# Moving mask squares to early self-attention steps and a key-rotation addition from GpSimd to VectorE in a decoder layer

### What does this kernel compute?

```python
kv_c = kv @ W_kvc                              # 256 -> 64
k_rope = _rope(kv_c @ W_kr, lk)                # [x1*cos - x2*sin, x1*sin + x2*cos]
scores = (einsum(q_nope, k_nope) + einsum(q_rope, k_rope)) * scale
qs = seg_id[:, :, None]
good = (k_ids <= qs) & (k_ids >= qs - LOOKBACK)   # LOOKBACK = 8
scores = jnp.where(good[:, None, :, :], scores, NEG)
out = softmax(scores) @ v ...
```

### Which lines change?

The mask's work moves from steps 16 to 47 of self-attention to steps 7 to 15: in each of steps 7 to 14 GpSimd now does both operations of one tile, and VectorE compares that tile one step later. The key-rotation addition of cross-attention moves from GpSimd to VectorE, in the same step ("qc"), behind VectorE's own work for the query; GpSimd's waits for it go too. The columns of the key's rotary weights and of its table change places, so that the DMA moves the upper half of `turned_k` down (and `moved_k` needs 64 partitions instead of 128) and both operands of the addition lie in partitions 0 to 63, its output in 64 to 127.

```diff
--- before.py
+++ after.py
@@ -147,8 +147,7 @@
     s_ql, s_kl, s_vl, s_yl, s_ptl = (sem("a_" + n) for n in ("ql", "kl", "vl", "yl", "ptl"))
     s_bias, s_top, s_exp, s_eps, s_acc = (sem("a_" + n) for n in ("bias", "top", "exp", "eps", "acc"))
 
-    MASK_AT = 2 * NT
-    MASK_STEP = 4
+    MASK_AT = NT - 1
     LOW_AT = 20
     W_AT = (4, 5)
     WP = WCOLS // len(W_AT)
@@ -483,9 +482,8 @@
                     if j == MASK_AT - 1:
                         dve.wait_ge(late["s_seg"], 3 * 16)
                         nc.vector.tensor_copy(late["segf"][:, :], late["seg"][:, :]).then_inc(late["s_segf"], 1)
-                    i, part_ = divmod(j - MASK_AT, MASK_STEP)
-                    if 0 <= i < NT and part_ == 3:
-                        mask_of(i)
+                    if MASK_AT < j <= MASK_AT + NT:
+                        mask_of(j - MASK_AT - 1)
                     if LOW_AT <= j < LOW_AT + 3 + CC:
                         low_weights(j - LOW_AT)
 
@@ -511,21 +509,16 @@
                 wait(pool, s_whi, 2 * h + part_ + 1)
                 nc.gpsimd.tensor_tensor(W[:, parity, 1, cols], w_stage[:, cols], W[:, parity, 0, cols], ALU.subtract).then_inc(s_wlo, 1)
 
-            def mask_squares(n):
+            def square_of_tile(i):
 
                 segf, keys, s_square = late["segf"], late["keys"], late["s_square"]
-                i, part_ = divmod(n - MASK_AT, MASK_STEP)
-                if not 0 <= i < NT or part_ not in (0, 2):
-                    return
                 m = square[:, i % 2]
-                if part_ == 0:
-                    pool.wait_ge(late["s_segf"], 1)
-                    wait(pool, late["s_mask"], i - 1)
-                    nc.gpsimd.tensor_tensor(m, segf[:, i * BT:(i + 1) * BT].unsqueeze(2).to_broadcast([P, BT, T]),
-                                            keys[:, :].unsqueeze(1).to_broadcast([P, BT, T]), ALU.subtract).then_inc(s_square, 1)
-                else:
-                    pool.wait_ge(s_square, 2 * i + 1)
-                    nc.gpsimd.tensor_tensor(m, m, m, ALU.mult).then_inc(s_square, 1)
+                pool.wait_ge(late["s_segf"], 1)
+                wait(pool, late["s_mask"], i - 1)
+                nc.gpsimd.tensor_tensor(m, segf[:, i * BT:(i + 1) * BT].unsqueeze(2).to_broadcast([P, BT, T]),
+                                        keys[:, :].unsqueeze(1).to_broadcast([P, BT, T]), ALU.subtract).then_inc(s_square, 1)
+                pool.wait_ge(s_square, 2 * i + 1)
+                nc.gpsimd.tensor_tensor(m, m, m, ALU.mult).then_inc(s_square, 1)
 
             def slot(g, j, n, has):
                 if has(3):
@@ -551,7 +544,8 @@
                     h = next_head(g, j)
                     if h is not None:
                         low_w(h, (j // NT + 1) % 2, W_AT.index(j % NT))
-                    mask_squares(n)
+                    if isinstance(n, int) and n == j and MASK_AT <= j < MASK_AT + NT:
+                        square_of_tile(j - MASK_AT)
 
             low_w(0, 0, 0)
             low_w(0, 0, 1)
@@ -675,7 +669,7 @@
         @block.sync
         def _(sp):
             sp.wait_ge(s_turn, 1)
-            sp.dma_start(moved[R:P, :], turned[0:R, :]).then_inc(s_moved, 16)
+            sp.dma_start(moved[0:R, :], turned[R:P, :]).then_inc(s_moved, 16)
 
         @block.tensor
         def _(pe):
@@ -766,7 +760,7 @@
             fold_low(2)
             dve.wait_ge(s_moved, 16)
             dve.wait_ge(s_turn, 1)
-            nc.vector.tensor_tensor(kf[R:P, 0, :], turned[R:P, :], moved[R:P, :], ALU.add).then_inc(s_kadd, 1)
+            nc.vector.tensor_tensor(kf[R:P, 0, :], turned[0:R, :], moved[0:R, :], ALU.add).then_inc(s_kadd, 1)
             for k in range(3, len(folds)):
                 fold_low(k)
 
@@ -841,7 +835,7 @@
             "kf": sb("kf", [P, 2, TILE], F32), "kl": sb("kl", [P, 2, TILE], BF16),
             "KVf": sb("KVf", [P, 2, PB, P], F32), "KVl": sb("KVl", [P, 2, TILE], BF16),
             "xf": sb("xf", [P, CC, TILE], F32), "xl": sb("xl", [P, CC, TILE], BF16),
-            "turned_k": sb("turned_k", [P, TILE], F32), "moved_k": sb("moved_k", [P, TILE], F32),
+            "turned_k": sb("turned_k", [P, TILE], F32), "moved_k": sb("moved_k", [R, TILE], F32),
             "identb": sb("identb", [P, P], BF16), "ones": sb("onesf", [P, P], F32), "magic": ffn["magic"], "identh": ffn["identh"]}
     WQ, WB, qcf, qcl, kf, kl, KVf, KVl, xf, xl, turned_k, moved_k, identb = (kept[n] for n in (
         "WQ", "WB", "qcf", "qcl", "kf", "kl", "KVf", "KVl", "xf", "xl", "turned_k", "moved_k", "identb"))
@@ -945,7 +939,7 @@
                 if step(n)[0] == "kr":
                     wait(sp, s_kturn, turns_before(n + 1))
                     wait(sp, s_kadd, turns_before(n))
-                    sp.dma_start(moved_k[R:P, :], turned_k[0:R, :]).then_inc(s_kmoved, 16)
+                    sp.dma_start(moved_k[0:R, :], turned_k[R:P, :]).then_inc(s_kmoved, 16)
                 if g == 4 and j + 3 < NT:
                     wait(sp, s_step, steps_before(n))
                     load_ctx(j + 3)
@@ -1189,6 +1183,11 @@
                     wait(dve, s_kmoved, 16 * (tile - 1))
                     nc.vector.tensor_tensor(by_token(turned_k[:, :]), by_token(oP[:, :]), tabs[:, 2, :].unsqueeze(1).to_broadcast([P, BT, T]),
                                             ALU.mult).then_inc(s_kturn, 1)
+                if kind == "qc":
+                    wait(dve, s_kmoved, 16 * tile)
+                    wait(dve, s_kturn, tile)
+                    wait(dve, s_s, HP * (tile - 1))
+                    nc.vector.tensor_tensor(kf[R:P, tile % 2, :], turned_k[0:R, :], moved_k[0:R, :], ALU.add).then_inc(s_kadd, 1)
                 if 0 <= u < NT:
                     own = slice(u * PB, (u + 1) * PB)
                     if g in (2, 3):
@@ -1250,15 +1249,6 @@
                     wait(pool, s_kadd, j)
                     wait(pool, s_s, HP * (j - 1))
                     low_of(nc.gpsimd, kl[:, j % 2, :], kf[:, j % 2, :]).then_inc(s_kl, 1)
-                if step(n)[0] == "qc":
-                    tile = step(n)[2]
-                    wait(pool, s_kmoved, 16 * tile)
-                    wait(pool, s_kturn, tile)
-                    wait(pool, s_s, HP * (tile - 1))
-                    wait(pool, s_norm, n - NORM_AT + 1)
-                    wait(pool, s_ol, n - PROJ_AT + 1)
-                    nc.gpsimd.tensor_tensor(kf[R:P, tile % 2, :], turned_k[R:P, :], moved_k[R:P, :], ALU.add).then_inc(s_kadd, 1)
-                    wait(pool, s_kadd, tile)
                 if g == 4 and 1 <= j < NT:
                     wait(pool, s_out, outs_before(HP * j))
                     wait(pool, s_o, HP * (j - 1))
@@ -1473,7 +1463,7 @@
     ang = (np.arange(T)[:, None] * freq).T
     cos, sin = np.concatenate([np.cos(ang)] * 2), np.concatenate([-np.sin(ang), np.sin(ang)])
     cos, sin = (t.reshape(2, half, T).transpose(1, 0, 2).reshape(R, T) for t in (cos, sin))
-    rope = np.concatenate([np.tile(cos * SCALE, (2, 1)), np.tile(-sin * SCALE, (2, 1)), np.concatenate([sin, cos])], axis=1)
+    rope = np.concatenate([np.tile(cos * SCALE, (2, 1)), np.tile(-sin * SCALE, (2, 1)), np.concatenate([cos, sin])], axis=1)
     keys = np.tile(np.arange(T) + LOOKBACK / 2, (P, 1))
     return {"ident": np.eye(P, dtype=np.float32), "bias": bias.astype(np.float32),
             "rope": rope.astype(np.float32), "keys": keys.astype(np.float32)}
@@ -1500,7 +1490,7 @@
     swap = np.concatenate([np.arange(R // 2, R), np.arange(R // 2)])
     W_kr, pairs = np.asarray(inputs["L0_xattn_W_kr"]), np.arange(R).reshape(2, R // 2).T.reshape(R)
     arrays["qr"] = np.asarray(inputs["L0_xattn_W_qr"]).reshape(QC, H, R)[:, :, pairs].reshape(QC, H * R)
-    arrays["wkr"] = np.concatenate([W_kr[:, swap[pairs]], W_kr[:, pairs]], axis=1)
+    arrays["wkr"] = np.concatenate([W_kr[:, pairs], W_kr[:, swap[pairs]]], axis=1)
     for short, name in (("uqT", "L0_xattn_W_uq"), ("ukT", "L0_xattn_W_uk"), ("uvT", "L0_xattn_W_uv"),
                         ("wgT", "L0_ffn_w_gate"), ("wuT", "L0_ffn_w_up"), ("wdT", "L0_ffn_w_down")):
         arrays[short] = np.asarray(inputs[name]).T
```

### What did one profiled run look like?

One profiled execution on the slowest core, in us unless ns is written; L12 is line 12 of the kernel. 1 busy time (PEld: TensorE's weight loads), 2 busy tenths in 40 slices (PEclk: granted clock), 3 DMA queues, 4 the chain that ended last, 5 costly groups with the idle time before them and its releaser, 6 DMA issues. The chain is left out here.

```text
span 1511.1 us, 54056 instructions
## 1 busy us (share of the span) xinstructions
PE 1384.8 (92%) x19830; PEld 1039.3 (69%) x20034; DVE 1175.9 (78%) x2757; ACT 1261.2 (83%) x4047; POOL 1257.4 (83%) x1299
## 2 busy tenths in 40 slices
PE   5899999999999999999999999678999999974997
PEld 3677777777777777777777777536777777763554
DVE  4777887777777777777777778667888888864997
ACT  5888888888888888888888887379999999995797
POOL 4889999999889889889898898358898899862787
PEclk9999999999999999999999999699999999998999
DMA  7610000000000000000000000043444433331012
GB/s 235 159 43 17 16 3 16 13 6 17 3 17 16 3 16 17 2 17 16 3 16 17 3 3 2 5 164 95 114 108 108 111 98 96 99 78 29 1 43 71
DMA packets 58372, 71.69 MB, mean 47 GB/s; under 512 B 14560, under 2 KB 42528, under 8 KB 58112
## 3 DMA queue, kind: packets, MB, share of 16 engines
q1 hardware_dynamic: 58112, 68.22, 15.6%
HBM read 29.39 MB, written 4.19 MB: 22 GB/s over the span
## 5 line engine op out<-in xcount | busy, mean ns | idle before, releaser
L443 DVE SCALAR_TENSOR_TENSOR X<-projP,r,X 128x256 f32<-128x256 f32 x512 | 211.2, 475 | 3.2 <-PE projP L260 3.2
L240 PEld LDWEIGHTS svP<-W,xT 128*128 128x128 bf16 x3072 | 182.2, 98 | 30.6 <-DVE scores L430 0.7
L507 POOL TENSOR_TENSOR y_sql<-y_sq 128x512 bf16<-128x512 f32 x128 | 133.5, 1043 | 73.3 <-ACT y_sq L327 73.0
L211 PE MATMUL qkssP<-xT,W 128*128 128x512 bf16 x641 | 161.8, 383 | 33.6 <-issue 20.4
L240 PE MATMUL svP<-W,xT 128*128 128x128 bf16 x3072 | 192.4, 219 | 0.0
L211 PE MATMUL kP<-xT,W 128*128 128x512 bf16 x768 | 187.8, 381 | 0.0
L260 PE MATMUL projP<-W,y 128*128 128x256 bf16 x1024 | 177.9, 276 | 2.1 <-POOL yl L507 2.1
L342 ACT ACTIVATE probs<-scores,ntop 128x64 f32<-128x64 f32 x512 | 170.5, 339 | 4.4 <-DVE ntop L433 4.2
L1088 ACT ACTIVATE x_probs<-xsP,x_ntop 128x64 f32<-128x64 f32 x512 | 152.2, 325 | 17.3 <-DVE x_ntop L1162 16.5
L507 POOL TENSOR_TENSOR k_sql<-k_sq 128x512 bf16<-128x512 f32 x128 | 133.1, 1040 | 23.3 <-ACT k_sq L347 22.0
L802 POOL TENSOR_TENSOR qhl<-qh 128x1024 bf16<-128x1024 f32 x64 | 121.2, 1893 | 30.8 <-issue 23.1
(11 more groups left out here) (254 smaller groups left out, 4885.6 us busy)
## 6 DMA issues: line engine op xcount, KB each, us to landing
x_turned<-x_turn SPq DMA_DIRECT2D x128, 128.0 KB, 2.0
oB<-oA SPq DMA_DIRECT2D x256, 64.0 KB, 2.0
w_stage<-in_wqkvp SPq DMA_DIRECT2D x16, 512.0 KB, 3.3
x_stage<-in_xT SPq DMA_DIRECT2D x8, 512.0 KB, 4.1
X<-in_x SPq DMA_DIRECT2D x1, 4096.0 KB, 17.5
x_stage<-in_ctxT SPq DMA_DIRECT2D x8, 512.0 KB, 4.4
out<-X SPq DMA_DIRECT2D x7, 512.0 KB, 2.9
okv<-in_L_xattn_W_o SPq DMA_DIRECT2D x1, 2048.0 KB, 12.0
```

The costliest lines, as they stand in the source:

```text
L211: last = nc.tensor.matmul(dst[:, :], weight(parity, u, i, c), xT[:, z, c, tok], start=(c == 0 and k == 0), stop=(c == CC - 1 and k == 2))
L240: last = nc.tensor.matmul(svP[:, b * D:(b + 1) * D], xT[:, u, c, t * TILE + b * P:t * TILE + (b + 1) * P], weight(parity, z, 2, c), start= ...
L443: last = nc.vector.scalar_tensor_tensor(acc, projP[:, b * C:(b + 1) * C], r[:, PB + b:PB + b + 1], acc, ALU.mult, ALU.add)
L507: return nc.gpsimd.tensor_tensor(dst[:, :], src[:, :], high(src, slice(None), 0, TILE), ALU.subtract)
```

### How long did it take before?

| | |
|---|---|
| median of 3 runs | 1512.91 us (1512.4 to 1514.43) |
| profiled execution, its own time | 1512.91 us |
| its span in the trace | 1511.1 us |
| PE / PE weight load busy | 1384.8 us (92%) / 1039.3 us (69%) |
| DVE (VectorE) busy | 1175.9 us (78%) |
| ACT (ScalarE) busy | 1261.2 us (83%) |
| POOL (GpSimd) busy | 1257.4 us (83%) |
| stretch 142 to 372 us (steps 16 to 47, with the mask's work): PE, DVE, ACT, POOL busy of 230 us | 221.1, 183.1, 192.4, 214.8 us |
| stretch 372 to 600 us (self-attention without mask work): the same of 228 us | 222.8, 176.9, 195.0, 202.0 us |
| stretch 1000 to 1290 us (cross-attention): the same of 290 us | 269.5, 244.2, 273.5, 255.1 us |
| one mask operation | GpSimd 1042 and 1039 ns, VectorE 484 ns (medians of 8) |
| segment ids: DMA issued | 53.4 and 54.0 us, landing 2.9 to 4.0 us later |
| key-rotation addition | GpSimd 1268 ns (median of 7), VectorE 689 ns (the first tile's) |

### What did the forecast say?

GpSimd was taken to become the limit in eight consecutive self-attention steps, with ScalarE nearly full in cross-attention. The terms summed as 1512.9 + 7.8 - 4.0 - 2.5 = 1514.2 us, range 1509.5 to 1518.0.

### Faster or slower?

New time over old: 1.0067, so slower.

| | before | after |
|---|---|---|
| median | 1513.23 us (1512.4 to 1514.43, 4 runs) | 1524.32 us (1519.49 to 1526.07, 4 runs) |
| ratio to before | | 1.0067, 95% interval 1.0043 to 1.0092 |
| profiled execution: own time / span | 1512.91 / 1511.1 us | 1523.39 / 1521.5 us |

The account below looks back on a forecast made before the run.

Parts of the forecast that it names:

- The burst: Self-attention steps 7 to 14: two squares operations each make GpSimd the limit, 66.2 us against 57.46 us, net +7.8 us.
- the freed heads: Self-attention: four heads where a squares operation meets the weight split pay 1.0 us each; moving the mask returns 4.0 us.
- cross-attention: Key-rotation addition leaves GpSimd, ahead of the query's low part; 0.3 to 0.4 us per tile gets through, -2.5 us.
- the slack after the burst: Self-attention after step 14: one slack of about 1 us absorbs part of the 8.8 us loss, leaving +7.8 us.
- VectorE's addition: Cross-attention: VectorE does the key-rotation addition in about 0.69 us, inside its 1.35 us of idle time before the scores.

### Why was the prediction wrong?

Forecast was 1514.2 us (1509.5 to 1518.0), no difference that counts, as the sum of +7.8 us for eight overfull steps, -4.0 us for the heads freed of the mask's work, and -2.5 us in cross-attention. Measured was 1524.32 us against 1513.23 us, and in the profiled execution +10.4 us where +1.3 us was forecast. The burst was 3.9 us dearer than forecast, the freed heads brought 1.3 us more, cross-attention came out 4.5 us the other way, and 2.1 us lie in stages that the forecast left at nothing.

**The main cause of the slowdown** is that the change puts two squares operations of 1.04 us into each of eight consecutive steps of self-attention, in which GpSimd has only about 1 us left of 7.16 us. GpSimd then needs 8.3 us a step, 9.5 and 10.0 us in the two steps with the weight split, and TensorE waits for it: steps 7 to 15 take 76.11 us instead of 64.43 us, +11.7 us. With only the mask moved, which brings the burst's loss and the freed heads' gain together, the kernel took 1518.8 us against 1512.62 us (ratio 1.0037, 1.0021 to 1.0054). With the same sixteen operations at the same early place but one in a step, and none in the steps that have the weight split, it took 1510.35 us against 1512.62 us (0.9979). With two in a step, but 24 steps later, it was slow again by as much (1.0033). So it is what single steps were given, two operations in each and in two of them the weight split besides, and not the place.

**The burst's term was mis-sized: 7.8 us forecast, 11.7 us measured.** The mechanism was right: in the steps with the squares GpSimd is busy 61.85 of 63 us, and TensorE only 55.63 us of them. Counted were 6.0 + 2.0 = 8.0 us a step, from operations starting 1.00 us apart. Three things were left out. The second squares operation needs the first one's result, so it starts 1.12 us after it. In steps 9 to 15 `ql` takes 1.18 to 1.26 us and not 1.04 us (in step 8 it is `vl`, at 1.22 us), and each time VectorE's mask comparison, also from SBUF to SBUF, runs beside it (it starts at 92.64 us for 0.42 us, `ql` at 92.71 us for 1.24 us). No run took this meeting alone away, but the squares operation that the comparison meets in the kernel with one in a step took 1.22 to 1.28 us as well. These two are about 0.3 us a step, 8 x 0.3 = 2.4 us. And ScalarE, itself held up, delivers the high half of the weights late, 0.52 us in step 13; the first step loses 0.77 us in a wait of the same kind. Of the slack after the burst 0.97 us came back, as forecast.

**The gain of the freed heads was forecast as 4.0 us and measured as 5.3 us.** By the starts of `y_sql` from step 16 on, the four heads gave back 1.55, 1.75, 1.02 and 1.01 us. In the first two VectorE also prepares the later weights (steps 20 to 24), and the squares had stood beside that work: four GpSimd operations took 1.48 to 1.49 us there in the kernel before, and two in the changed one. These heads were priced like the others.

**The step that failed outright is cross-attention: -2.5 us forecast, +2.0 us measured** (-0.07 us in the tiles after the first, +2.04 us in the stretch from the end of self-attention to the end of the first tile). The prediction took the low part of the query (`qhl`), which stood behind the addition on GpSimd, for what TensorE waited for before the scores, and VectorE's idle 1.35 us for the effect. But `qhl` made in step n is read by the scores of step n + 2. In the trace of the kernel before (start, duration in us):

```profile
1107.37 0.12 PEld L831 LDWEIGHTS xoP<-xf,dqf 128*96 128x96 bf16 x1 [0.53 <-ACT oA L1095]
...
1107.68 1.89 POOL L802 TENSOR_TENSOR qhl<-qh 128x1024 bf16<-128x1024 f32 x1
...
1109.02 0.19 PE L1000 MATMUL xsP<-kf,qhl 128*128 128x64 bf16 x1
```

TensorE's score products start at 1108.96 us and read `qhl` from 1109.02 us on, while the `qhl` behind the addition ends only at 1109.57 us: it is not the one that they waited for. Before the scores TensorE does the "qc" product, and that starts when ScalarE has emptied the bank (`oA`), after 0.53 us of idle time of the weight load in both kernels; from the start of that product to the maximum it is 2.51 us before (1107.37 to 1109.88) and 2.51 us after (1116.20 to 1118.71). So the 1.27 us and the 1.04 us wait taken off GpSimd became idle time of GpSimd, and nothing of it reached the end.

**What it costs instead was not forecast.** Moved alone, the addition made the kernel slower: 1514.95 us against 1512.62 us (1.0017, 1.0006 to 1.0028). VectorE's addition was priced at 0.69 us by the only row of it, where nothing ran beside it; behind the query's additions it starts 0.5 us after GpSimd's `qhl` and takes 1.93 us. Both its inputs lie in SBUF, like GpSimd's. Put ahead of the query's additions it took 0.69 us all seven times, so this meeting is shown as the cause of its length. The Trainium skill has it in "SBUF — State Buffer", section "Who interferes with whom": a VectorE instruction with two SBUF inputs contends with a GpSimd instruction that reads SBUF, and the one that comes second waits for the whole of the other. An estimate by that rule is 1.89 us of `qhl`, less the 0.51 us it had run, plus 0.69 us, which is 2.07 us; the trace agrees to 0.14 us, as 1.93 us was measured. In the later tiles the 1.93 us fit into VectorE's idle time (310.43 us against 310.50 us). In the first tile they do not: the scores' maximum behind it, the fifth, comes 5.99 us after the one before and not 4.46 us, +1.53 us. TensorE then has a longer gap (0.27 us of work in 2 us where it had 0.65 us), and after it its granted clock falls to the lower level for about 4 us; from the fifth maximum to the seventh it is 11.62 us where it was 10.71 us, +0.91 us. All four kernels traced with the addition on VectorE show this gap and this fall, and none of the four with the addition on GpSimd does. From the end of self-attention to the end of the first tile it is 80.72 to 81.93 us with the addition on VectorE and 78.57 to 79.75 us with it on GpSimd. With the addition ahead of the query's, at 0.69 us, the fifth maximum comes 5.13 us after the fourth, so 0.86 us of the 1.53 us went with the meeting, and the 0.67 us that are left are about the addition's own 0.69 us. But the time was no better (1516.64 us against 1514.11 us, 1.0018), as VectorE then waits for the transfer and the tiles after the first take 311.74 us, 1.2 us more. So the length of the addition is only a part of its cost. The rest fits that VectorE has no room even for 0.69 us in the first tile. That the 0.9 us behind the fifth maximum are the lower clock's fits all traces, but no run took the clock's part alone away.

**What stays open.** The parts measured alone make 1.0037 x 1.0017 = 1.0054; the change measured 1.0067 (1.0043 to 1.0092), so they agree within the interval, and the 2 us between them need no further cause. In the profiled execution 1.6 us lie between cross-attention and feed-forward; that stretch takes from 45.9 to 49.4 us in the eight traces, whatever was changed, with a mean granted clock of 0.68 to 0.83 between 1380 and 1420 us. The order of these does not follow the edits (49.3 us with the squares spread, 49.4 us with the mask's move alone, 45.9 us before), so this part is not put down to the change.

### What carries over to other kernels?

In a software pipeline the price of extra work on an engine is set in each step: sixteen operations of 1.04 us cost about 3 us one in a step and 11 us two in a step, since the slack of about 1 us in each step of 7.16 us can't be saved up. Put fill-in work one piece in a step, keep it out of the steps that have something else, and count the wait between two operations that depend on each other. Before a wait is put down to an engine, look up which step's buffer the consumer reads: work whose result is read two steps later has a slack that the wait's name does not show, and here taking 2.3 us off its way brought nothing. An engine that has idle time in most tiles can still have none in the first one: look at the addition's new place in each tile, not in one.

### What did the runs show of the hardware?

- A VectorE addition of two SBUF tensors, 64x512 f32, took 0.69 us alone and 1.93 us when it started 0.5 us behind a GpSimd operation of 1.89 us that also reads SBUF.
- Two GpSimd operations of 128x512 follow each other in 1.00 us when independent and in 1.12 us when the second reads the first one's result.
- A GpSimd operation of 128x512 that takes 1.04 us took 1.22 to 1.28 us each time that it started 0.3 us or more before the end of VectorE's mask comparison (128x512, SBUF to SBUF). When the operation was the one already running, it mostly kept its 1.04 us and the comparison took up to 1.1 us and not 0.42 us.
- In cross-attention's first tile TensorE worked 0.27 us in the 2 us that begin 2 us behind the fifth maximum in four kernels, and in the 4 us behind them the mean granted clock was 0.57 to 0.66, that is mostly 1.2 GHz. In the four other kernels it worked 0.62 to 0.65 us there, and the granted clock stayed at 1.00, 2.4 GHz.
